# Selective scan: B's row read from PSUM by VectorE, and VectorE's work ordered by halves of the channels

**Profile.** How to read it: one execution, slowest core, us unless ns; L and a number is a source line. 1 busy time by engine, 2 the same in 40 slices (tenths; PEclk the granted TensorE clock), 3 DMA queues, 4 the chain that set the end, 5 groups by cost and what they waited for, 6 DMA issues and landing times. The chain is left out here.

```text
span 1978.3 us, 35429 instructions
## 1 busy us (share of the span) xinstructions
PE 1700.6 (86%) x10848; PEld 1360.9 (69%) x10848; DVE 1418.9 (72%) x2841; ACT 993.1 (50%) x2176; POOL 707.0 (36%) x610
## 2 busy tenths in 40 slices
PE   2656599969999989998999998898699999888986
PEld 1222288847777778876777777766488888787755
DVE  6999766687888456678787756655588888757643
ACT  3443233347777434337777753211378888733211
POOL 1676422226666102214566521200155555403000
PEclk8777699979999989998999998999899999998999
DMA  0000011110000011102000003298310000003885
GB/s 28 0 0 0 22 48 43 32 51 20 19 19 8 1 31 48 48 19 65 17 21 24 6 1 109 68 257 243 112 30 27 29 29 21 1 25 93 240 241 154
DMA packets 39478, 111.15 MB, mean 56 GB/s; under 512 B 5504, under 2 KB 23664, under 8 KB 32240
## 3 DMA queue, kind: packets, MB, share of 16 engines
q1 hardware_dynamic: 39408, 110.26, 19.3%
HBM read 109.19 MB, written 1.05 MB: 56 GB/s over the span
## 5 line engine op out<-in xcount | busy, mean ns | idle before, releaser
L1298 POOL TENSOR_TENSOR xn<-xn 128x512 f32<-128x512 f32 x138 | 179.2, 1298 | 268.3 <-DVE xn L1193 268.3
L1284 POOL TENSOR_SCALAR prob<-prob,recip 128x256 f32<-128x256 f32 (+2 forms) x256 | 229.5, 911 | 70.7 <-DVE recip L1177 70.5
L1088 ACT ACTIVATE prob<-banks,peak 128x256 f32<-128x256 f32 (+3 forms) x384 | 190.2, 501 | 109.0 <-DVE peak L1168 102.9
L937 PE MATMUL banks<-pt,v 128*128 128x256 f32 (+3 forms) x768 | 204.7, 410 | 6.9 <-ACT pt L1023 6.9
L937 PEld LDWEIGHTS banks<-pt,v 128*128 128x128 f32 x768 | 145.5, 191 | 73.9 <-issue 32.1
L892 PE MATMUL banks<-k_hi,q_hi 128*128 128x256 f32 (+2 forms) x384 | 152.9, 398 | 27.0 <-DVE k_lo L1184 26.9
L1168 DVE TENSOR_REDUCE peak<-banks 128x1 f32<-128x256 f32 (+3 forms) x384 | 161.0, 446 | 18.5 <-PE banks L896 16.0
L572 POOL TENSOR_TENSOR gu_lo<-gu,gu_hi 128x512 fp32r<-128x512 f32 x36 | 46.7, 1297 | 296.8 <-ACT gu_hi L530 296.8
L282 PE MATMUL acc<-term,ident 128*128 128x512 f32 x128 | 90.6, 870 | 70.2 <-POOL term L239 70.2
L913 PE MATMUL banks<-ident,prob 128*128 128x128 f32 x864 | 140.4, 279 | 3.2 <-DVE pt L1021 3.2
L239 POOL TENSOR_TENSOR term<-state,cs 128x1024 f32<-128x1024 f32 x32 | 117.6, 3693 | 67.8 <-DVE state L402 45.2
(11 more groups left out here) (253 smaller groups left out, 5300.6 us busy)
## 6 DMA issues: line engine op xcount, KB each, us to landing
wgu<-in_w_gu SPq DMA_DIRECT2D x32, 1408.0 KB, 15.2
wd<-in_w_d SPq DMA_DIRECT2D x32, 704.0 KB
gu<-in_w SPq DMA_DIRECT2D x36, 256.0 KB, 2.7
wd<-in_w SPq DMA_DIRECT2D x36, 128.0 KB, 2.0
wkv<-in_mha_kv SPq DMA_DIRECT2D x16, 256.0 KB, 2.6
wq<-in_mqa_q SPq DMA_DIRECT2D x16, 128.0 KB, 2.1
wo<-in_mqa_o SPq DMA_DIRECT2D x16, 128.0 KB, 2.2
wq<-in_gqa_q SPq DMA_DIRECT2D x16, 128.0 KB, 2.1
```

Of the source, the lines that this page charges most:

```text
L937: last = pe.matmul(o_bank[:, x * P:to], v[:, s, x, at:at + P], pt[:, s, x, first:first + to - x * P], start=(j == 0), stop=(j == NQ - 1))
L1088: last = act.activation(prob[:, s, cols[t]:cols[t] + n], s_bank[gi][:, psum_col[t]:psum_col[t] + n], ACT.Exp, bias=peak[:, s, t:t + 1], ac ...
L1284: last = pool.tensor_scalar(part, part, recip[:, s, t:t + 1], None, ALU.mult)
L1298: pool.tensor_tensor(cosed[:, r % 2, :], cosed[:, r % 2, :], swap[:, r % 2, :], ALU.add) \
```

**Old kernel.**

- Median of 3 runs: 1976.91 us
- Lowest and highest run: 1967.4 and 1982.37 us
- Span of the profiled execution, first to last instruction: 1978.3 us
- Selective scan, from the start to its last VectorE instruction: about 233 us
- Loop over the states, first product to last scan's end: 50.5 to 220.6 us
- Mean granted clock of TensorE over the span: 0.931 of full speed

**Task.**

```python
A = -jnp.exp(A_log)
x_dbl = hidden_states @ x_proj_w.T
dt_r, Bmat, Cmat = x_dbl[..., :16], x_dbl[..., 16:32], x_dbl[..., 32:]
delta = jax.nn.softplus(dt_r @ dt_proj_w.T + dt_proj_b)

def step(h, inp):
    u_t, delta_t, B_t, C_t = inp
    dA = jnp.exp(delta_t[:, :, None] * A)
    dBu = (delta_t * u_t)[:, :, None] * B_t[:, None, :]
    h = dA * h + dBu
    y_t = jnp.einsum('bdn,bn->bd', h, C_t)
    return (h, y_t)

y = scan(step) + u * D
```

**Modification.** It takes ScalarE's copy of B and its buffer `bs` away: VectorE's product reads `wide[:, 0]` in PSUM. `wide[:, 0]` has one buffer, so TensorE's spread of B for a state now waits for both products of the state before it (`driven`), and the look-ahead of the spreads falls from two states to one, for C also. The counter of the spreads is split in one for B and one for C. VectorE's order becomes: product, zeroing, scan for half 0, then the same for half 1, with one zeroing instruction for each half. Each scan now waits for the product and the zeroing right in front of it.

```diff
@@ gpsimd
                     for dc in range(NC):
                         wait(pool, c["state"], 2 * k + dc + 1, i, 4)
-                        wait(pool, c["copied"], 2 * (k + 1), i, 4)
+                        wait(pool, c["copied"], k + 1, i, 2)
@@ tensor
-            def spread(i, k):
+            def spread(i, n):
 
                 for which in range(2):
-                    wait(pe, c["copied"], 2 * k - 1 + which, i, 4)
+                    if which == 0:
+                        wait(pe, c["driven"], NC * n, i, 2 * NC)
+                    else:
+                        wait(pe, c["copied"], n, i, 2)
...
             pe.wait_ge(c["relu"].sem, 2)
+            LAST = N_STATE // 2 - 1
             spread(0, 0)
-            spread(0, 1)
-            with pe.Fori(0, N_STATE // 2 - 1) as i:
+            with pe.Fori(0, LAST) as i:
                 for k in range(2):
-                    spread(i, k + 2)
+                    spread(i, k + 1)
                     add_terms(i, k)
-            add_terms(N_STATE // 2 - 1, 0)
-            add_terms(N_STATE // 2 - 1, 1)
+            spread(LAST, 1)
+            add_terms(LAST, 0)
+            add_terms(LAST, 1)
@@ scalar
-                    for which, to in enumerate((bs, cs)):
-                        wait(act, c["spread"], 2 * k + which + 1, i, 4)
-                        if which == 0:
-                            wait(act, c["state"], 2 * k - 2, i, 4)
-                        else:
-                            wait(act, c["read"], 2 * k - 2, i, 4)
-                        act.activation(to[:, k, :], wide[:, which, :], ACT.Copy).then_inc(c["copied"].sem, 1)
+                    wait(act, c["spread_c"], k + 1, i, 2)
+                    wait(act, c["read"], 2 * k - 2, i, 4)
+                    act.activation(cs[:, k, :], wide[:, 1, :], ACT.Copy).then_inc(c["copied"].sem, 1)
@@ vector
                 for k in range(2):
-                    wait(dve, c["decay"], 2 * (k + 1), i, 4)
-
-                    dve.memset(decay[:, k, :, 0:T:SEQ], 0.0).then_inc(c["zeroed"].sem, 1)
-                    wait(dve, c["copied"], 2 * k + 1, i, 4)
+                    wait(dve, c["spread_b"], k + 1, i, 2)
                     for dc in range(NC):
-
                         wait(dve, c["state"], 2 * k + dc - 3, i, 4)
-                        dve.tensor_tensor(drive[:, k, dc, :], du[:, dc, :], bs[:, k, :], ALU.mult) \
+                        dve.tensor_tensor(drive[:, k, dc, :], du[:, dc, :], wide[:, 0, :], ALU.mult) \
                             .then_inc(c["driven"].sem, 1)
-                    wait(dve, c["zeroed"], k + 1, i, 2)
-                    for dc in range(NC):
+                        wait(dve, c["decay"], 2 * k + dc + 1, i, 4)
+                        dve.memset(decay[:, k, dc, 0:T:SEQ], 0.0).then_inc(c["zeroed"].sem, 1)
+                        wait(dve, c["zeroed"], 2 * k + dc + 1, i, 4)
                         wait(dve, c["driven"], 2 * k + dc + 1, i, 4)
                         wait(dve, c["read"], 2 * k + dc - 3, i, 4)
                         dve.tensor_tensor_scan(state[:, k, dc, :], decay[:, k, dc, :], drive[:, k, dc, :], 0.0,
                                                ALU.mult, ALU.add).then_inc(c["state"].sem, 1)
```

More of the change, by code:

```diff
@@ L184, in selective_scan @@
         ("size", 0), ("relu", 0), ("nega", 0), ("e", 0), ("lg", 0), ("over", 0), ("main", 0),
-        ("ready", 0), ("spread", 0), ("copied", 2), ("decay", 0), ("driven", 0), ("state", 4),
+        ("ready", 0), ("spread_b", 0), ("spread_c", 0), ("copied", 0), ("decay", 0), ("driven", 0), ("state", 4),
         ("read", 4), ("summed", 4), ("gated", 0), ("turned", 0), ("zeroed", 0), ("selected", 0), ("added", 0))}
@@ L204, in selective_scan @@
         sbuf(nc, "term", [P, 2, NC, T], F32) as term,
-        sbuf(nc, "bs", [P, 2, T], F32) as bs,
         sbuf(nc, "cs", [P, 2, T], F32) as cs,
@@ L264, in _ @@
             pe.wait_ge(c["selected"].sem, 1)
-            def spread(i, k):
+            def spread(i, n):
                 for which in range(2):
-                    wait(pe, c["copied"], 2 * k - 1 + which, i, 4)
+                    if which == 0:
+                        wait(pe, c["driven"], NC * n, i, 2 * NC)
+                    else:
+                        wait(pe, c["copied"], n, i, 2)
                     for s in range(NSEQ):
-                        n = 2 * i + (k + which * N_STATE)
-                        at = slice(n, n + 1) if isinstance(i, int) else bass.ds(n, 1)
+                        row = 2 * i + (n + which * N_STATE)
+                        at = slice(row, row + 1) if isinstance(i, int) else bass.ds(row, 1)
                         lhs = pick[:, at, :].rearrange("p o m -> p (o m)")
@@ L275, in spread @@
                                          stack[:, s * SEQ:(s + 1) * SEQ], start=True, stop=True)
-                    last.then_inc(c["spread"].sem, 1)
+                    last.then_inc(c["spread_c" if which else "spread_b"].sem, 1)
             def add_terms(i, k):
@@ L329, in _ @@
             act.wait_ge(c["ready"].sem, NC)
-            act.sem_inc(c["copied"].sem, c["copied"].prime)
             with act.Fori(0, N_STATE // 2) as i:
```

**Forecast.** VectorE, in one line with GpSimd's terms, paces the scan at 10.89 us a state. The last scan ending 24.0 us earlier plus 1.7 in the tail gives 25.7: 1978.3 becomes 1952.6, median about 1951; range 1933 to 1965.

**Outcome.** The kernel now needs 1.4% less time.

The changed kernel takes 1952.28 us (median of 4 runs, 1938.57 to 1956.53) where the kernel before takes 1977.8 (4 runs). The ratio is 0.9856, with a 95% interval of 0.9808 to 0.9904; it is an estimate of its own and not the quotient of the two medians, which is 0.987. Forecast were 1951 us and a ratio of 0.987. In a later comparison the same kernel took 1955.41 (6 runs) against 1980.4, ratio 0.9876 (0.9824 to 0.9929).

The account below looks back on a forecast made before the run.

Parts of the forecast that it names:

- The line of scans, terms and products: Scan loop before: four VectorE pieces and two GpSimd terms run one after another, 10.96 us a state, measured 10.89.
- the exclusion: VectorE instructions with two SBUF inputs and GpSimd's keep each other out for their whole length; first to start wins.
- The product from PSUM is free of it: VectorE's product reading B in PSUM runs beside GpSimd's term, at about 1.25 us, bounds 1.2 and 3.3.
- Rival B: The product from PSUM excludes GpSimd after all: half 5.43 us, gain 3 us, time 1974; chance 0.07.
- A half of 4.70 us: Half a state: term's start 0.15 to 0.24, term 2.33, then 2.13 to 2.20 until the waiting scan ends; 4.61 to 4.77.
- Rival A: A scan doesn't wait for a running term; VectorE's 7.1 us or TensorE's 8.4 sets the state: 1919 to 1936; chance 0.10.
- The start: Start of the scan stage: first product no longer waits for B's copy; first scan at 48.7 instead of 52.78.
- Product, zeroing and the added waits at nothing: VectorE's work between scans lies beside GpSimd's term and costs nothing, with 1.0 us of cover left.
- TensorE's shorter look-ahead at nothing: Spreading B one state ahead instead of two costs nothing: B is ready 2.2 us before the next product wants it.
- Rival C: TensorE's accumulation becomes the bound: mild 1959 to 1969, chance 0.09; hard, slower than before (1985), chance 0.04.
- The tail: After the last scan only one term is left instead of two: 7.5 us instead of 9.26, 1.7 us less.

Follow-up runs that it names:

- short terms: Changed kernel, but GpSimd multiplies only the first 64 of the 1024 tokens of each term; 1915.17 us, ratio 0.9692 against the kernel before.
- B from PSUM alone: Changed kernel, but with VectorE's order product, product, zeroing, scan, scan; 1949.86 us, ratio 0.9849 against the kernel before.
- order alone: VectorE's order as in the changed kernel, product reading B's copy in SBUF, other engines as in the kernel before; 1976.37 us, ratio 0.9974.

**Why the prediction was right.**

*The line of scans, terms and products* as the bound: right. It took the experiments on VectorE's and GpSimd's meeting to show it, and each went as the exclusion says: a scan or product and a term get in each other's way when the VectorE instruction has two inputs in SBUF, and not when one of the two is in PSUM. Instructions with a single input, in SBUF, were not looked at.

*The product from PSUM is free of it* (taken at 1.25 us, bounds 1.2 and 3.3): right, 1186 to 1221 ns beside running terms. Rival B is out.

*A half of 4.70 us* (4.61 to 4.77): (196.33 − 50.61)/31 = 4.70. The step with no row behind it, that a scan waits for a running term, holds: 2.14 us after the term, forecast 2.13 to 2.20. Rival A is out, by the change's own rows and by the short terms.

*The start*: scan forecast 3.0 us after the last `du` begins, measured 48.32 − 45.34 = 2.98.

*Product, zeroing and the added waits at nothing*: right, and there was more cover than I gave, 1.3 to 1.4 us instead of 1.0. The scan was issued 1.20 us after the end of the one before (56.56 and 55.36), where I had 1.4 to 1.5, and the term ended 2.52 after it, not 2.48. Both errors lie under cover; they show only in the scans' recorded length, 3.5 and not 3.2.

*TensorE's shorter look-ahead at nothing*: right. VectorE is idle for 0.4 us in all ahead of the 32 products, and that is ahead of the first. Rival C is out for this order; behind terms in a row (B from PSUM alone) the shorter look-ahead begins to show, with 0.7 us at two places.

*The tail*: the one term that was mis-sized. I had 7.5 us from the last scan's end, measured 202.31 − 196.33 = 6.0. The last four accumulation matmuls took 1.98 us, at the full clock of 2.4 GHz (granted clock 1.00 from 198.87 to 200.85), and I had priced them at the lower one from the earlier trace rows, as 3.4 us. So 25.7 forecast and 27.2 measured in the stretch differ by this 1.5 us. The profiled execution ended 31.1 us earlier than the one before; 27.6 of it were there when the next stage's first load was issued (233.95 before, 206.38 after), and the other 3.5 lie in stages that the change doesn't touch.

*One sum of the prediction* is off without bearing on the forecast. Rival A's state is 7.1 us in its text and 7.3 in its gain; with 7.1 its lower end is 1916 and not 1919, and the short terms, which are its case, took 1915.17.

The sum was better than a whole run could show, and that the median came within 1.3 us of 1951 is partly luck: the second comparison gave 1955.41. What follows the scan is the same work in all these kernels and took 1740.8 us in the profile of the change, 1743.8 in its second profile and 1751.8 with B from PSUM alone; over all nine profiles it is 1740.8 to 1758.1, at a mean granted clock of 0.94 or 0.95 in each. Why it varies was not studied.

**What to carry to other kernels.**

Where VectorE and GpSimd both work on SBUF, look in the timeline at who is running when an operation is issued, not at busy sums: the wait is recorded inside whichever comes second, and it moves to another operation when the order changes. Give the second input of VectorE's elementwise work from PSUM, if a matmul has put it there anyway, and place that work beside GpSimd's; a copy to SBUF made for speed can be what costs. And before choosing the finest interleaving, count how often it makes the two engines change places: two terms in a row cost 0.6 us less per state than two single ones, and moving one of them to the "busy" engine took another 0.75 us off the state (8.80 to 8.05). All of this was seen with f32 operations of 128x1024 on one core.

**What the runs showed of the hardware that was not expected.**

- The product from PSUM is not dearer: a mean of 1190 ns with B from PSUM, and 1195 ns with B from SBUF in the same order (order alone). The fixed extra that the Trainium skill gives in "VectorE: DVE Perf Modes", in the section on the TRN2 errata, 120 cycles from PSUM against 58 from SBUF, does not show as a difference between the two.
- The scan excludes GpSimd in both directions: a term issued some 0.2 us into a scan ended 2.13 to 2.14 us after it, where a term takes 2.33 alone, and a scan behind a term finished 2.14 us after it.
- The zeroing (128x2, f32, into SBUF) runs in 0.06 us beside a running term (56.43, inside the term from 55.52 to 57.88), as long as the first one with no term beside it (48.18): it doesn't wait.
